# Queries' sums in groups of four chunks, ScalarE writing the scattered rows' weights, experts chosen before they are weighed

## The edit

Four things change. A group of queries holds four chunks and the ring two slots, so the ring holds eight chunks as it did, and all tables are written anew for 64 groups. ScalarE, not GpSimd, writes the weight behind each row that is scattered, both copies in one instruction, and takes groups 17 to 19 of the queries between them (`Q_ROWS`). `gating` becomes `choose`, still in four parts, of which three no longer stand behind the last logits, and `weigh`, once for all tokens, behind one exponential. The signal to TensorE that the choice is made is given before `weigh`.

```diff
-QG = 2
+QG = 4
 NQ = NCH // QG
 POOL_TAPS = 3
-QRING = 4
+QRING = 2
 STEPS = 12
 
 
-Q_UNITS = {49: 1, 50: 2, 53: 3, 58: 4, 61: 5, 62: 6, 64: 7, 66: 8, 68: 9, 70: 10, 71: 11, 76: 12, 80: 13, 82: 14, 83: 15, 84: 16,
-     114: 17, 119: 18, 121: 19, 123: 20, 125: 21, 126: 22, 128: 23, 130: 24, 132: 25, 137: 26, 140: 27, 142: 28, 144: 29,
-     146: 30, 147: 31, 148: 32}
-Q_SCATTER = 44
-Q_HALVES = {0: 45, 1: 46, 2: 48, 14: 49, 15: 50, 16: 51, 17: 52, 18: 53, 19: 54, 20: 55, 21: 56, 22: 57, 23: 58, 24: 59, 25: 61, 26:
-     62, 27: 64, 40: 65, 41: 66, 42: 67, 43: 68, 44: 69, 45: 71, 46: 72, 47: 73, 48: 74, 49: 75, 50: 76, 51: 77, 52: 78, 53:
-     80, 65: 81, 66: 82, 67: 83, 68: 84, 69: 85, 70: 86, 71: 87, 72: 88, 73: 89, 74: 90, 75: 91, 76: 92, 77: 93}
-Q_LAST = {0: 96, 10: 97, 12: 98, 13: 99, 14: 100, 16: 101, 17: 102, 18: 103, 20: 104, 21: 105, 22: 106, 24: 107, 25: 108, 26: 109,
-     28: 110, 29: 111, 30: 112, 42: 113, 44: 114, 45: 115, 46: 116, 48: 117, 49: 118, 50: 119, 52: 120, 53: 121, 54: 122, 55:
-     128}
-Q_TILES = {1: 96, 13: 97, 15: 98, 16: 99, 17: 100, 19: 101, 20: 102, 21: 103, 23: 104, 24: 105, 25: 106, 27: 107, 28: 108, 29: 109,
-     31: 110, 32: 111, 33: 112, 45: 113, 47: 114, 48: 115, 49: 116, 51: 117, 52: 118, 53: 119, 55: 120, 56: 121, 57: 122, 58:
-     123, 60: 124, 61: 125, 62: 126, 64: 127, 65: 128}
-G_STORE5, G_HEADS7, G_STORE6 = 4, 11, 36
+Q_UNITS = {50: 1, 59: 2, 63: 3, 67: 4, 71: 5, 81: 6, 85: 7, 88: 8, 123: 9, 127: 10, 131: 11, 140: 12, 144: 13, 148: 14, 154: 15}
+Q_SCATTER = 20
+Q_ROWS = {35: 17, 45: 18, 55: 19}
+Q_HALVES = {2: 21, 4: 22, 6: 23, 7: 24, 19: 25, 21: 26, 23: 27, 25: 28, 27: 29, 28: 30, 30: 31, 32: 32, 44: 33, 46: 34, 47: 35, 49:
+     36, 51: 37, 53: 38, 55: 39, 57: 40, 68: 41, 70: 42, 72: 43, 74: 44, 76: 45}
+Q_LAST = {0: 46, 1: 47, 3: 48, 15: 49, 18: 50, 21: 51, 23: 52, 26: 53, 29: 54, 31: 55, 34: 56, 46: 57, 48: 58, 51: 59, 54: 60, 55:
+     64}
+Q_TILES = {1: 46, 4: 47, 6: 48, 18: 49, 21: 50, 24: 51, 26: 52, 29: 53, 32: 54, 34: 55, 37: 56, 49: 57, 51: 58, 54: 59, 57: 60, 59:
+     61, 62: 62, 65: 63}
+G_STORE5, G_HEADS7, G_STORE6 = 8, 15, 39
 KEPT = NG - B
 LN_EPS = 1e-5
 RMS_EPS = 1e-6
@@ -866,10 +862,18 @@
                     takes(Q_UNITS.get(tau * UNITS + w, 0))
             takes(2 * NQ)
 
-            for hf in range(4):
-                act.wait_ge(s["gmax"], hf + 1)
-                r = slice(hf * HG, (hf + 1) * HG)
-                A(expd[:, r, :].rearrange("p b e -> p (b e)"), shifted[:, r, :].rearrange("p b e -> p (b e)"), ACT.Exp).then_inc(s["gexp"], 1)
+            act.wait_ge(s["gmax"], 4)
+            A(expd[:, :, :].rearrange("p b e -> p (b e)"), shifted[:, :, :].rearrange("p b e -> p (b e)"), ACT.Exp).then_inc(s["gexp"], 1)
+
+
+            act.wait_ge(s["pos_ready"], 1)
+            act.wait_ge(s["zero_out"], TILES * 16)
+            for g in range(NG):
+                sl = g % RING
+                if g >= RING:
+                    act.wait_ge(scat_s[sl], g // RING * 32)
+                A(rowpair[:, sl, :, D:D + 1].rearrange("p a o -> p (a o)"), wsel[:, :, g:g + 1].rearrange("p a o -> p (a o)"), ACT.Copy).then_inc(s["pair_w"], 1)
+                takes(Q_ROWS.get(g, 0))
 
 
             def rows_ev(k, js):
@@ -1099,9 +1103,7 @@
                 if g >= RING:
                     pool.wait_ge(scat_s[sl], g // RING * 32)
                 pool.wait_ge(pair_in_s[sl], 32 * (g // RING + 1))
-                for a in range(2):
-                    G.tensor_copy(rowpair[:, sl, a, D:D + 1], wsel[:, a, g:g + 1]).then_inc(s["pair_w"], 1)
-                pool.wait_ge(s["pair_w"], 2 * g + 2)
+                pool.wait_ge(s["pair_w"], g + 1)
                 for a in range(2):
                     G.indirect_dma_start(xs_dram, bass.IndirectOffsetOnAxis(posi[:, a, g:g + 1], 0), rowpair[:, sl, a, :],
                                          None).then_inc(scat_s[sl], 16)
@@ -1244,10 +1246,11 @@
                 return ap.rearrange("p a (b o) -> p a b o", o=1).broadcast_to(shape) if len(ap.shape) == 3 else \
                     ap.rearrange("p (a o) -> p a o", o=1).broadcast_to(shape)
 
-            def gating(hf):
+            def choose(hf):
+
                 r = slice(hf * HG, (hf + 1) * HG)
                 full = [P, HG, E, E]
-                sh, sl_, ex, cs = shifted[:, r, :], sel[:, r, :], expd[:, r, :], csum[:, r]
+                sh, sl_ = shifted[:, r, :], sel[:, r, :]
                 go(V.tensor_reduce(lmax[:, r], logits[:, r, :], AX, ALU.max))
                 V.tensor_tensor(sh, logits[:, r, :], last_of(lmax[:, r], E), ALU.subtract).then_inc(s["gmax"], 1)
                 dve.wait_ge(s["gmax"], hf + 1)
@@ -1259,17 +1262,20 @@
                 go(V.tensor_tensor(cmp_gt, cmp_gt, cmp_eq, ALU.add))
                 go(V.tensor_reduce(sl_, cmp_gt, AX, ALU.add))
                 go(V.tensor_scalar(sl_, sl_, 1.5, None, ALU.is_lt))
-                dve.wait_ge(s["gexp"], hf + 1)
-                go(V.tensor_tensor(ex, sl_, ex, ALU.mult))
+
+            def weigh():
+
+                ex, cs = expd[:, :, :], csum[:, :]
+                dve.wait_ge(s["gexp"], 1)
+                go(V.tensor_tensor(ex, sel[:, :, :], ex, ALU.mult))
                 go(V.tensor_reduce(cs, ex, AX, ALU.add))
                 go(V.reciprocal(cs, cs))
-                go(V.tensor_tensor(comb[:, r, :], ex, last_of(cs, E), ALU.mult))
+                go(V.tensor_tensor(comb[:, :, :], ex, last_of(cs, E), ALU.mult))
 
             def flat(ap):
                 return ap.rearrange("p a b -> p (a b)")
 
             def dispatch():
-                V.tensor_copy(csum[:, 0:1], csum[:, 0:1]).then_inc(s["sel_ready"], 1)
                 go(V.memset(seg[:, :, :], 1.0))
                 go(V.memset(seg[:, :, 0:1], 0.0))
                 dve.wait_ge(s["pre_full"], 1)
@@ -1550,10 +1556,15 @@
                     chunk(tau, n)
                 finish(tau)
                 if tau == 1:
+                    dve.wait_ge(s["lg_free"], NB - 2)
+                    dve.wait_ge(s["tables_done"], 1)
+                    for hf in range(3):
+                        choose(hf)
                     dve.wait_ge(s["lg_free"], NB)
-                    dve.wait_ge(s["tables_done"], 1)
-                    for hf in range(4):
-                        gating(hf)
+                    choose(3)
+                    V.tensor_copy(delta[:, 0:1], delta[:, 0:1]).then_inc(s["sel_ready"], 1)
+                    dve.wait_ge(s["sel_ready"], 1)
+                    weigh()
                     dispatch()
 
 
```

## The computation

```python
def step(S, inp):                       # 1024 steps, 128 (batch, head) states of 16 x 16
    qt, kt, vt, at, bt = inp
    v_hat = jnp.einsum('bij,bi->bj', S, kt)
    err = vt - v_hat
    S = at[:, None, None] * S + bt[:, None, None] * (kt[:, :, None] * err[:, None, :])
    o = jnp.einsum('bij,bi->bj', S, qt)
    return (S, o)
...
gates = jax.nn.softmax(xf @ gate_w, axis=-1)
topw, topi = jax.lax.top_k(gates, K)    # K = 2 of E = 8
topw = topw / jnp.sum(topw, axis=-1, keepdims=True)
combine = jnp.sum(topw[:, :, None] * jax.nn.one_hot(topi, E, dtype=xf.dtype), axis=1)
...                                     # h = gelu(ln(xf @ w1 + b1)), y = h @ w2 + b2 of each expert
out = jnp.einsum('ted,te->td', y, combine)
...
xn = _layernorm(x, axis=-1)
s = _L0_attn_ref(xn, ...)
g = _silu(_L0_ffn_ref(xn, ...))
return x + s * g
```

## The kernel as it stood

| | us |
|---|---|
| median of three runs | 2852.01 |
| profiled execution | 2870.31 |
| its span | 2868.6 |
| VectorE busy | 2633.5 |
| TensorE busy, matmuls (weight loads, which overlap them) | 2007.5 (1346.8) |
| GpSimd busy | 1138.5 |
| ScalarE busy | 1058.3 |

### Profiler output for the unedited kernel

One profiled execution on the slowest core, in us unless ns is written; L12 is line 12 of the kernel. 1 busy time (PEld: TensorE's weight loads), 2 busy tenths in 40 slices (PEclk: granted clock), 3 DMA queues, 4 the chain that ended last, 5 costly groups with the idle time before them and its releaser, 6 DMA issues.

```text
span 2868.6 us, 35550 instructions
## 1 busy us (share of the span) xinstructions
PE 2007.5 (70%) x11430; PEld 1346.8 (47%) x11430; DVE 2633.5 (92%) x4255; ACT 1058.3 (37%) x2669; POOL 1138.5 (40%) x1260
## 2 busy tenths in 40 slices
PE   2979999999930447789998999889931445314442
PEld 1434665456610445457765677557730344304442
DVE  7188898999989999999989899899969999999995
ACT  4545344544110003455545545455422332222320
POOL 5141012200008871511133111321169887898742
PEclk9989999999965678899999999999975677656776
DMA  7458422322213663233322422233143544334311
GB/s 179 138 170 283 155 78 74 97 91 78 74 42 96 193 209 112 69 99 107 114 78 89 156 83 71 89 104 135 53 100 78 144 98 91 70 81 96 79 35 46
DMA packets 287202, 303.47 MB, mean 106 GB/s; under 512 B 31860, under 2 KB 264088, under 8 KB 282792
## 3 DMA queue, kind: packets, MB, share of 16 engines
q1 hardware_dynamic: 262440, 267.56, 30.2%
q0 software_dynamic: 24576, 33.64, 5.7%
HBM read 170.87 MB, written 130.24 MB: 105 GB/s over the span
## 4 chain that ended last, share of the span: by engine, by line
PE 52%; DVE 25%; POOL 11%; issue 5%; ACT 3%; DMA 3%; SPq 1%; ACTq 0%; POOLq 0%; DVEq 0%
PE q_ps L643 11%; PE y_ps L729 9%; PE t_ps L582 9%; PE h_ps L582 8%; PE h_ps L702 7%; POOL xs_scratch L1106 4%; DVE work L1461 4%; DVE d_ps L1452 3%; DVE work L1447 3%; DVE prod_q L1481 3%; ACT xT L886 2%; PE t_ps L712 2%; PE h_ps L704 2%; POOL svar L1115 2%; PE x_ps L686 1%
## 5 line engine op out<-in xcount | busy, mean ns | idle before, releaser
L643 PE MATMUL q_ps<-prod_q,ident 128*128 128x128 f32 x4096 | 584.5, 311 | 413.6 <-DVE prod_q L1481 402.1
L643 PEld LDWEIGHTS q_ps<-prod_q,ident 128*128 128x128 f32 x4096 | 566.5, 224 | 442.9 <-DVE prod_q L1481 418.6
L1115 POOL TENSOR_SCALAR svar<-ssq 128x1 f32<-128x1 f32 x156 | 88.7, 568 | 760.2 <-ACT xhl L895 758.5
L1461 DVE TENSOR_TENSOR work<-work 128x512 f32<-128x512 f32 x512 | 381.7, 745 | 0.5
L1481 DVE TENSOR_TENSOR prod_q<-d_ps,qg 128x1024 f32<-128x1024 f32 x256 | 311.3, 1216 | 46.7 <-PE q_ps L643 46.7
L1447 DVE TENSOR_TENSOR work<-d_ps,wu 128x512 f32<-128x512 f32 x512 | 350.8, 685 | 0.3
L1452 DVE TENSOR_REDUCE d_ps<-work 128x32 f32<-128x512 f32 x512 | 350.0, 684 | 0.3
L1466 DVE TENSOR_REDUCE delta<-work 128x128 f32<-128x512 f32 x512 | 345.3, 674 | 0.3
L729 PE MATMUL y_ps<-wp,passing 128*128 128x256 f32 x1248 | 309.2, 391 | 0.6 <-ACT passing L912 0.6
L842 ACT ACTIVATE work<-q_ps 128x128 f32<-128x128 f32 x128 | 35.5, 277 | 707.5 <-PE q_ps L643 677.5
L1129 POOL DMA_INDIRECT row_flat<-ys_scratch,posi x128 | 241.9, 1889 | 55.1 <-DMA row_flat<-xn_scratch 18.2
(11 more groups left out here) (228 smaller groups left out, 3462.8 us busy)
## 6 DMA issues: line engine op xcount, KB each, us to landing
qkv_scratch<-passing SPq DMA_DIRECT2D x96, 256.0 KB, 2.5
kqv<-qkv_scratch SPq DMA_DIRECT2D x24, 1024.0 KB, 9.0
xs_scratch<-zeros SPq DMA_DIRECT2D x39, 514.0 KB, 4.3
xT<-xs_scratch SPq DMA_DIRECT2D x39, 514.0 KB, 5.0
wp<-w_scratch SPq DMA_DIRECT2D x39, 512.0 KB
wp<-in_w SPq DMA_DIRECT2D x39, 512.0 KB
ys_scratch<-row_flat SPq DMA_DIRECT2D x78, 256.0 KB, 2.5
row_flat<-xh_scratch SPq DMA_DIRECT2D x128, 128.0 KB, 2.7
```

The costliest lines, as they stand in the source:

```text
L643: last = nc.tensor.matmul(q_ps[:, 0:QG * DH * CH].rearrange("p (k x) -> p k x", k=QG), ident[:, :], src[:, :, i, :], start=i == 0, stop=i ...
L1461: at_o[h] = step(V.tensor_tensor(po[h], kg[:, n, :, :].rearrange("p (o i) c -> p o i c", o=1).broadcast_to(JIC), bc_mid(uj[:, n, h * HJ:(h ...
```

## Timing with the edit

Slower: a run takes 2.0% more time than it did.

| | us |
|---|---|
| before, median (beside the runs of after) | 2853.0 (2846.75 to 2855.87) |
| after, median | 2908.38 (2904.54 to 2912.23) |
| ratio, 95% interval | 1.0197 (1.0175 to 1.0219) |
| profiled execution of after | 2904.54 |
| its span | 2902.8 |

The change makes the kernel 2.0% slower, 55 us; the forecast was 2807 us, 45 us faster. The profiled execution of before took 2870.31 us, above all of its timed runs, so the two traces show 34 us of the 55.

What follows compares the result with a forecast made beforehand. VectorE, busy 2633 of 2869 us, was taken to bound the kernel. Of 101 us of its waits, 26, 20 and 10 us stay, saving 45 us: 2852 - 45 = 2807 us, 8 times in 10 between 2772 and 2838 us.

Steps and rivals of the forecast that it cites:

- A sum of four costs about what two sums of two cost: On TensorE, a group of four costs 8.1 us against 8.5 us; some 10 to 15 us saved over the expert tiles.
- VectorE keeps its 2633 us: VectorE's busy time over the whole kernel stays 2633 us, so savings elsewhere count only through what it waits for.
- Of the waits for slots and ends of blocks, 90 us, 56 us stay: VectorE's waits, 46.7 us for slots and 43.7 us at block ends, were to shrink to 26, 20 and 10 us.
- 26 us in the projection: Wait kept in the projection: 21 us for the first slot, plus 5 us as the first query comes one unit later.
- 20 us beside the expert tiles: Wait left to VectorE among the expert tiles, of its 42 us there, as slots in fours pass on less slack.
- 10 us after them: Wait left to VectorE at the start of the last tiles, of the 21 us there.
- The expert tiles start some 45 us sooner: GpSimd loses 38.1 us of one-column copies and waits around them, so experts start some 45 us sooner.
- The choice of experts gives 10 us: In the choice of experts, VectorE's 5.3 us wait for the exponentials ends, with about 5 us more.
- The other side: VectorE waits at hand-overs after four chunks, 10 us more in each of six later blocks: 2900 us; slower had chance 0.06.

## Afterwards

### Why the prediction was wrong

I had forecast 2807 us, 45 us faster, and the kernel takes 2908.38 us, 55 us slower (ratio 1.0197, 1.0175 to 1.0219).

VectorE lays the products of the queries into a ring of slots that holds eight chunks, and writes a slot again once TensorE has summed it; a table fixes after which unit of the projection, and after which half (256 rows) of an expert tile, TensorE turns to these sums.

**The main cause** is the grouping with its new places, by which VectorE waits longer for slots and for the sums at the ends of blocks, 130.8 us for 90.4: with groups of two at the places of before, and all else of the change kept, the kernel took 2831.44 us beside 2866.63 us of the kernel before, a ratio of 0.987. Grouping and places cost 1.0197 / 0.9873 = 1.033, and the rest of the change gives 1.3% back. Taken in one order, the places first, the 3.3% split in two:

- **The places, 1.9%**, in which three places of stores and loads are counted too. Groups of four, asked for where the kernel before asked for the second of its two groups of two, took 2870.58 us beside 2866.78 us, a ratio of 1.0006, against 1.0197 at the places of the change. The new tables ask later. The chunks up to 96 are asked for by half 7 of the expert tiles instead of half 2, five halves of some 13 us, on the footing of an earlier start of the tiles; but from the start of block 2 to the first tile's load it is 206.3 us for 232.5, only 26 us less. The recurrence stood 28.8 us there, with the ring full, and block 2 took 338.2 us for 304.7. In the projection all groups but the first are asked for later, by one unit to ten; putting just these places back into the kernel of 1.0006 made it 1.0095.
- **The size of the groups, 1.3%.** At the old places, groups of four with two slots took 1.0006 and groups of two with four slots 0.9873. The ring holds eight chunks both times, but a slot of four is free only when all four chunks are summed, and its sum can be asked for only when the fourth is there. At the first turn of the ring in block 3 VectorE waited 22.96 us with fours and not at all with twos. Whether the fewer slots or the size of the group costs this was not tried apart; a ring of more slots of four would tell.

The two shares depend on each other. At the change's places groups of two took 1.0329, so there groups of four are 1.3% faster and not slower: both have the same places then, and one sum of four is shorter than two of two. At the old places groups of two have twice as many places as groups of four, and the first chunks of a block are summed one half earlier.

Point by point:

- *A sum of four costs about what two sums of two cost, 8.1 us for 8.5 with the hand-over.* Right in kind, and the saving was larger than written: the sum ran 7.17 us among the tiles, not 7.7. It counts only where VectorE waits for TensorE, and did not make up for the later places.
- *VectorE keeps its 2633 us; only its waits can end.* Right: it is 2638 us, and the outcome is a matter of waits.
- *Of the waits for slots and ends of blocks, 90 us, 56 us stay.* This is the step that failed. They became 89.5 + 41.3 = 130.8 us. I left 26 us in the projection, where it was 51.3 us, 20 us beside the expert tiles, where it was 75.1 us, and 10 us after them, where it was 4.3 us. I wrote this as if the new tables fitted the new pace, and did not lay them beside the old ones group by group. Done in advance, with 13 us a half, this shows a delay of up to five halves, 65 us, against an earlier start that I had put at 45 us and that was 26 us.
- *The expert tiles start some 45 us sooner.* Too much. The 38 us of copies on GpSimd went, but its scatters now stood 40.6 us for which the profile names no releaser; before, this was 18.4 us and another 16.5 us behind the copies. And the first expert tile's load came 15 us earlier, 26 us counted from the start of block 2. The tiles ended 2 us later than before all the same. With the weights back on GpSimd the kernel took a ratio of 1.0272 against 1.0197, so that part was worth 0.7% of the time even here.
- *The choice of experts gives 10 us.* Right: 58.8 us became 48.5 us.
- *The other side: a slot handed over only after four chunks, 10 us in each of six later blocks, 2900 us.* The time came out close to this, and in part by luck. The mechanism is worth 1.3%, some 38 us, at the old places, and falls on the blocks unevenly: against groups of two it cost 11 us in block 0, 28 us in block 3 and 11 us in block 4, and nothing in blocks 1, 2, 5 and 6. The places, which I had not named, are the larger part. I gave this way 0.06, far too little.

What stays open: the traces account for 34 us of the 55, since the profiled execution of before took longer than all its timed runs. The shares of 1.9% and 1.3% are each known to some 0.4%, and rest on sets of runs in which the kernel before took 2853.0, 2866.63 and 2866.78 us. Whether groups of four would win at places made for them was not tried; at the old places they tie with the kernel before, and lose 1.3% to groups of two.

### What to carry to other kernels

Where engines are interleaved by a fixed table, a change of group size is a change of the table: list for each group the place before and after, in time of the slower engine, and compare with how much sooner that stretch really starts. A ring of half as many slots of twice the size holds as much but gives each slot back later, by the time to write the rest of the group and to reach the next place where its sum may be asked for. A saving on the engine that isn't the bottleneck buys nothing if the bottleneck engine waits longer for its turn.

### What the runs showed of the hardware

- Sums of four at the same places beat sums of two by 1.3% (1.0197 and 1.0329): an f32 instruction of 256 columns took 224 ns among the expert tiles and one of 128 columns 119 ns (7.17 and 3.81 us over 32), and the hand-over to ScalarE of some 0.5 us comes half as often. I had expected twice 120 ns, since eight instructions of 256 columns with changing weights take 1.99 us, 249 ns each. A row ends with the end of its last instruction, so its mean is a little too long. From the first start to the start of the instruction behind, the eight take 1.93 us (1115.16 to 1117.09), 241 ns each, and the 32 take 7.01 us, 219 ns each. Both kinds load weights for every instruction; that the sums load the identity each time may be what makes them quicker, and no run isolates it.
- GpSimd's issue of a scatter is mostly 0.96 us, but in the first 55 us of the scatter single ones took up to 4.95 us, while VectorE ran the long operations that prepare a block. In the kernel after, GpSimd's timeline:

```profile
878.80 1.08 POOL L1108 DMA_INDIRECT xs_scratch<-row_flat,posi  x1 [0.30 <-issue]
880.18 4.95 POOL L1108 DMA_INDIRECT xs_scratch<-row_flat,posi  x1 [0.30 <-issue]
885.43 0.98 POOL L1108 DMA_INDIRECT xs_scratch<-row_flat,posi  x1 [0.31 <-DMA row_flat<-xh_scratch]
```

  and VectorE's:

```profile
879.89 4.41 DVE L1364 TENSOR_TENSOR kqv<-kqv,rinv 128x4096 f32<-128x4096 f32 x1
884.33 0.20 DVE L1367 COPY gq<-decay 128x32 f32<-128x32 f32 x1
```

  The long issue ends 0.8 us after VectorE's 4.41 us operation. The Trainium skill ("GPSIMD Engine Reference", "Specifications") says that GpSimd shares its way into SBUF with VectorE and contends with instructions of VectorE with two SBUF inputs; this pair of rows agrees, though no run here isolates it.
- A slow operation of GpSimd can reach TensorE. In the kernel after, a GpSimd operation on one column, which mostly takes 0.55 us (median of 156), took 13.21 us while VectorE prepared block 4; ScalarE waited for it, and TensorE for ScalarE. GpSimd's timeline, then TensorE's:

```profile
1544.98 0.60 POOL L1119 TENSOR_TENSOR srstd<-svar,minus_half 128x1 f32<-128x1 f32 x1
1546.03 13.21 POOL L1119 TENSOR_TENSOR srstd<-svar,minus_half 128x1 f32<-128x1 f32 x1
```

```profile
1547.83 0.66 PE L708 MATMUL t_ps<-ident,passing 128*128 128x128 f32 x4
1560.01 1.11 PE L708 MATMUL t_ps<-ident,passing 128*128 128x128 f32 x4 [11.52 <-ACT passing L905]
```

  The longest of this operation in the kernel before is 4.73 us. In this one execution it is 11.5 of the 17 us by which the expert tiles took longer than before; whether other executions have it is not known.
